# Records sorted on TensorE with one-hot products; degrees as a stage with all 224 unit scatters beside it

### What is the reference?

```python
row, col = (edge_index[0], edge_index[1])          # src, dst
deg = jax.ops.segment_sum(ew_sl, row_sl, num_segments=N)
dinv = jnp.where(deg > 0, jax.lax.rsqrt(deg), 0.0)
norm = dinv[row_sl] * ew_sl * dinv[col_sl]
xw = h6_all @ W
msgs = xw[col_sl] * norm[:, None]
h7 = jax.ops.segment_sum(msgs, row_sl, num_segments=N) + b
```

### What does the change do?

The count by `src` and `rank` go, and `sort_edges` (`so`) takes their place. It again walks 16 blocks of 2 x 3328 edges (two halves). Each block and half is sorted for itself: the prefix sum starts at 0, the records of one node tile are padded to whole runs of 4, TensorE turns the positions into columns, and VectorE makes from each position two one-hot matrices, `pick_lo` (128 wide) and `pick_hi` (28 wide), multiplies the latter by the three values of the edge, and TensorE's products put the three values at their sorted place. ScalarE copies them out. So 32 sorts leave 7 x 128 units each, a unit being 4 records of 12 bytes. GpSimd scatters whole units, 128 with each instruction: 32 x 7 = 224 instructions. All of them stand beside the degrees, and none beside a later stage (the calls there find nothing left). The zeros are written beside `so`, in 32 transfers on ScalarE's queue. With the padding, the second graph layer walks 434 blocks in 482 steps in place of 416 in 464; the first is as it was.

```diff
+RUN = 4
+SORTS = HALVES * RANK_BLOCKS
+UNITS = -(-(RANK_LEN + TILES * (RUN - 1)) // (RUN * P))
+HIGH = UNITS * RUN
+FIELDS = 3
+BATCH = RANK_COLS // 2
+REC1_ROWS = SORTS * UNITS * RUN * P
+MOST1 = EDGES + SORTS * TILES * (RUN - 1)
+BLOCKS1 = -(-MOST1 // WIDTH)
+STEPS1 = MOST1 // WIDTH + TILES
...
+def sort_edges(c, name, ids, consts, vals, sorted_, dest, tab, beside=None):
...
+            def count_runs(k):
                 u = k % 2
                 dve.wait_ge(loaded[k % B], 16 * HALVES * (k // B + 1))
+                if k >= 2:
+                    dve.wait_ge(placed, k - 1)
+                nc.vector.tensor_scalar(hit[:, u], ids_b[:, k % B], bucket[:, 0:1], None, ALU.is_equal).then_inc(hits, 1)
+                dve.wait_ge(hits, k + 1)
+                nc.vector.tensor_tensor_scan(run[:, u], unit[:], hit[:, u], 0.0, ALU.mult, ALU.add).then_inc(scanned, 1)
+                dve.wait_ge(scanned, k + 1)
+                nc.vector.tensor_scalar(runs_i[:, 0, k:k + 1], run[:, u, RANK_LEN - 1:RANK_LEN], float(RUN - 1), None, ALU.add).then_inc(numbered, 1)
+                dve.wait_ge(numbered, 3 * k + 1)
+                nc.vector.tensor_scalar(runs_i[:, 1, k:k + 1], runs_i[:, 0, k:k + 1], RUN.bit_length() - 1, None,
+                                        ALU.arith_shift_right).then_inc(numbered, 1)
+                dve.wait_ge(numbered, 3 * k + 2)
+                nc.vector.tensor_copy(runs[:, k:k + 1], runs_i[:, 1, k:k + 1]).then_inc(numbered, 1)
+
+            def put(k):
+                u = k % 2
+                dve.wait_ge(based, k + 1)
+                nc.vector.tensor_copy(first[:, k:k + 1], pu[u][:, 0:1])
+                nc.vector.tensor_scalar(before_first[:, k:k + 1], pu[u][:, 0:1], float(RUN), -1.0, ALU.mult, ALU.add).then_inc(based_kept, 1)
+                dve.wait_ge(based_kept, k + 1)
                 if k >= 1:
+                    dve.wait_ge(positioned, k)
+                nc.vector.scalar_tensor_tensor(place[:], run[:, u], before_first[:, k:k + 1], hit[:, u], ALU.add, ALU.mult).then_inc(placed, 1)
+
+            def split_positions(k):
...
+                nc.vector.scalar_tensor_tensor(hi[:], part[:, 0], float(RUN), part[:, 1], ALU.mult, ALU.add).then_inc(split, 1)
+                dve.wait_ge(split, 4 * k + 4)
+
+            def pick(k):
+                for b in range(4):
+                    h, c0, n, v = b // 2, b % 2 * BATCH, k * 4 + b, b % 2
+                    if n >= 2:
+                        dve.wait_ge(multiplied, n - 1)
+                    cols = slice(c0, c0 + BATCH)
+                    nc.vector.tensor_tensor(pick_hi[:, v], node_ids[:, 0:HIGH].unsqueeze(1).broadcast_to([P, BATCH, HIGH]),
+                                            hi[:, h, cols].unsqueeze(2).broadcast_to([P, BATCH, HIGH]), ALU.is_equal).then_inc(weighted, 1)
+                    nc.vector.tensor_tensor(pick_lo[:, v], node_ids[:, 0:P].unsqueeze(1).broadcast_to([P, BATCH, P]),
+                                            lo[:, h, cols].unsqueeze(2).broadcast_to([P, BATCH, P]), ALU.is_equal)
+                    dve.wait_ge(weighted, n + 1)
+                    j = h * (COLS // HALVES) + k * RANK_COLS + c0
+                    nc.vector.tensor_tensor(moved[:, v], pick_hi[:, v].unsqueeze(2).broadcast_to([P, BATCH, FIELDS, HIGH]),
+                                            vals[:, :, j:j + BATCH].rearrange("p f c -> p c f").unsqueeze(3).broadcast_to([P, BATCH, FIELDS, HIGH]),
+                                            ALU.mult).then_inc(picked, 1)
+
+            for k in range(K + 2):
+                if k < K:
+                    count_runs(k)
+                if 1 <= k <= K:
+                    put(k - 1)
                 if k >= 2:
+                    split_positions(k - 2)
+                    pick(k - 2)
+
...
+            for k in range(K + 2):
+                if k < K:
+                    pe.wait_ge(numbered, 3 * k + 3)
+                    if k >= 2:
+                        pe.wait_ge(based_kept, k - 1)
+                    nc.tensor.matmul(pu[k % 2][:, 0:1], consts["within"][:], runs[:, k:k + 1], start=True, stop=True).then_inc(based, 1)
+                if 1 <= k <= K:
+                    q = k - 1
+                    pe.wait_ge(placed, q + 1)
+                    if q >= 2:
+                        pe.wait_ge(split, 4 * (q - 2) + 1)
+                    for n in range(RANK_COLS):
+                        last = nc.tensor.matmul(pp[q % 2][:, n * HALVES:(n + 1) * HALVES], place[:, n * P:(n + 1) * P], halves[:], start=True, stop=True)
+                    last.then_inc(positioned, 1)
+                if k >= 2:
+                    q = k - 2
+                    for b in range(4):
+                        h, v = b // 2, b % 2
+                        pe.wait_ge(picked, q * 4 + b + 1)
+                        if v == 0 and q >= 1:
+                            pe.wait_ge(copied, (q - 1) * 2 + h + 1)
+                        for n in range(BATCH):
+                            last = nc.tensor.matmul(ps[h][:, 0:FIELDS * HIGH], pick_lo[:, v, n],
+                                                    moved[:, v, n].rearrange("p f q -> p (f q)"),
+                                                    start=v == 0 and n == 0, stop=v == 1 and n == BATCH - 1)
+                        last.then_inc(multiplied, 1)
+            pe.wait_ge(small_done, 4)
+            nc.tensor.matmul(pu[0][:, 0:1], consts["before"][:], tot[:, 0:1], start=True, stop=True).then_inc(product, 1)
+            pe.wait_ge(small_done, 8)
+            nc.tensor.matmul(pu[1][:, 0:K], consts["leap"][:], end[:, 5], start=True, stop=True).then_inc(product, 1)
+            pe.wait_ge(leapt, 1)
+            for k in range(K):
+                pe.wait_ge(reached, k + 1)
+                if k >= 2:
+                    pe.wait_ge(kept, k - 1)
+                for j in range(UNITS):
+                    last = nc.tensor.matmul(pp[k % 2][:, j * HALVES:(j + 1) * HALVES], ge[:, k % 2, j * P:(j + 1) * P], leap[:, k], start=True, stop=True)
+                last.then_inc(sent, 1)
...
-                for j in range(UNROLL):
+                for j in range(UNITS):
                     pool.indirect_dma_start(
-                        out=self.rec1, out_offset=bass.IndirectOffsetOnAxis(ap=stage[:, u, j, 0:1], axis=0),
-                        in_=stage[:, u, j, 1:1 + REC1], in_offset=None,
-                    ).then_inc(gone[u], 16)
...
-            tile_ids(c, a["src"], a["dst"], ids_src, ids_dst, rec0, rec1, posrec, a["src_cols"], a["dst_cols"], a["ew_cols"])
+            tile_ids(c, a["src"], a["dst"], ids_src, ids_dst, rec0, vals, a["src_cols"], a["dst_cols"], a["ew_cols"])
             with ExitStack() as ctx_o:
                 check = OrderCheck(c, ctx_o, a["dst"], ones, unsorted)
-                count(c, "cd", ids_dst, consts, tab[0], base[0], beside=check.beside)
-            count(c, "cs", ids_src, consts, tab[1], base[1])
-            rank(c, "rk", ids_src, consts, base[1], posrec, ident, pos_flat)
-        scatter = RecordScatter(c, ctx, posrec, rec1)
-        with ExitStack() as ctx_z:
-            zeros = c.sb(ctx_z, "zeros", [P, CHUNKS0 * D // 4], FP32)
+                count(c, "cd", ids_dst, consts, tab[0], beside=check.beside)
+            zeros = c.sb(ctx_c, "zeros", [P, CHUNKS0 * D // 16], FP32)
             zeroed = c.nc.alloc_semaphore(name="fill_zeroed")
-
-            filling = Prefetch(c, "fill", [(xs[i].rearrange("(p r) d -> p (r d)", p=P)[:, j * n * D // 4:(j + 1) * n * D // 4],
-                                            zeros[:, 0:n * D // 4])
-                                           for i, n in enumerate((CHUNKS0, CHUNKS1)) for j in range(4)], after=(zeroed, 1))
-
-            def while_counting(block):
+            filled = c.nc.alloc_semaphore(name="fill_filled")
+
+            def fill(block):
                 @block.gpsimd
                 def _(pool):
                     pool.memset(zeros[:], 0.0).then_inc(zeroed, 1)
-                filling.both(block)
-                scatter.part(block, "dg", 12)
-            degrees(c, posrec, dinv, dinv_row, ident, consts, beside=while_counting)
+
+                @block.scalar
+                def _(act):
+                    act.wait_ge(zeroed, 1)
+                    for x, n in zip(xs, (CHUNKS0, CHUNKS1)):
+                        rows_of = x.rearrange("(p r) d -> p (r d)", p=P)
+                        for j in range(16):
+                            act.dma_start(rows_of[:, j * n * D // 16:(j + 1) * n * D // 16], zeros[:, 0:n * D // 16]).then_inc(filled, 16)
+
+            def fill_done(block):
+                @block.gpsimd
+                def _(pool):
+                    pool.wait_ge(filled, 16 * 32)
+            sort_edges(c, "so", ids_src, consts, vals, sorted_, dest, tab[1], beside=lambda b: (fill(b), fill_done(b)))
+        scatter = UnitScatter(c, sorted_, dest, rec1)
+        with ExitStack() as ctx_d:
+            first = len(c.live)
```

(128 more changed lines are left out.)

367 lines of the change are left out of this document (213 added, 154 removed).

### What did one profiled run look like?

How to read it: one execution, slowest core, us unless ns; L and a number is a source line. 1 busy time by engine, 2 the same in 40 slices (tenths; PEclk the granted TensorE clock), 3 DMA queues, 4 the chain that set the end, 5 groups by cost and what they waited for, 6 DMA issues and landing times. The chain is left out here.

```text
span 5181.9 us, 76277 instructions
## 1 busy us (share of the span) xinstructions
PE 3314.0 (64%) x17759; PEld 2452.4 (47%) x17760; DVE 2280.2 (44%) x4824; ACT 575.2 (11%) x1772; POOL 2819.6 (54%) x2875
## 2 busy tenths in 40 slices
PE   0166814777777778514996006666666699928992
PEld 0015812444444445414995004444444499928992
DVE  5898915665656654421432234444444442120112
ACT  0030001000000003101331000000000043412330
POOL 0005876777777766666777757777777600030004
PEclk9978956999999999657998557777777799969996
DMA  6624005444444432453231363333333321151114
GB/s 168 145 68 169 1 2 151 134 134 134 134 134 135 134 100 56 120 191 92 71 71 43 106 196 106 106 107 106 107 106 107 102 89 55 48 170 40 36 36 156
DMA packets 507566, 540.13 MB, mean 104 GB/s; under 512 B 204310, under 2 KB 433799, under 8 KB 505927
## 3 DMA queue, kind: packets, MB, share of 16 engines
q0 software_dynamic: 120608, 258.52, 16.9%
q1 hardware_dynamic: 257373, 195.68, 14.4%
q10 hardware_dynamic: 129514, 85.10, 5.2%
HBM read 422.43 MB, written 116.55 MB: 104 GB/s over the span
## 5 line engine op out<-in xcount | busy, mean ns | idle before, releaser
L1304 PE MATMUL e_pa<-e_rows,e_pick 128*128 x1856 | 703.3, 530 | 637.3 <-DVE e_pick L1256 625.0
L1451 POOL DMA_INDIRECT rec<-sr_stage x832 | 903.7, 1086 | 287.8 <-issue 246.0
L1232 POOL DMA_INDIRECT e_rows<-y,e_rec x832 | 788.7, 948 | 292.7 <-issue 213.8
L1232 POOL DMA_INDIRECT e_rows<-xn,e_rec x832 | 792.3, 952 | 267.5 <-issue 230.2
L1304 PEld LDWEIGHTS e_pa<-e_rows,e_pick 128*128 128x128 f32 x1856 | 441.0, 259 | 899.4 <-issue 837.4
L1304 PE MATMUL e_pa<-e_msg,e_pick 128*128 128x256 f32 x1856 | 526.1, 406 | 239.9 <-DVE e_msg L1252 238.5
L1304 PEld LDWEIGHTS e_pa<-e_msg,e_pick 128*128 128x128 f32 x1856 | 315.8, 190 | 439.1 <-issue 354.6
L1256 DVE TENSOR_SCALAR e_pick<-node_ids,e_rec 128x128 f32 x928 | 285.1, 378 | 509.1 <-SPq L1195 458.2
L1798 PE MATMUL x_po<-w,x_ht 128*128 x1744 | 402.9, 379 | 0.0
L1248 DVE TENSOR_TENSOR e_pick<-node_ids,e_rec 128x256 f32 x464 | 196.9, 424 | 385.5 <-SPq L1195 314.6
L1293 PE MATMUL e_pe<-w_edge,e_attr 64*128 64x256 f32 x1856 | 327.7, 430 | 19.6 <-DMA e_attr<-in_attr_pairs 19.6
(11 more groups left out here) (237 smaller groups left out, 4672.7 us busy)
## 6 DMA issues: line engine op xcount, KB each, us to landing
e_attr<-in_attr_pairs ACTq DMA_DIRECT2D x464, 64.0 KB
x_x<-xs SPq DMA_DIRECT2D x162, 128.0 KB
ys<-x_y ACTq DMA_DIRECT2D x162, 128.0 KB
xs<-zeros SPq DMA_DIRECT2D x4, 3392.0 KB, 23.7
cd_ids<-ids_dst SPq DMA_DIRECT2D x32, 416.0 KB, 10.2
cs_ids<-ids_src SPq DMA_DIRECT2D x32, 416.0 KB, 10.0
rk_ids<-ids_src SPq DMA_DIRECT2D x32, 416.0 KB, 5.5
rec<-sr_stage POOLq DMA_INDIRECT x832, 2.1
```

Source lines behind the costliest of these rows:

```text
L1232: pool.indirect_dma_start(out=rows[:, u, k], out_offset=None, in_=table, in_offset=bass.IndirectOffsetOnAxis(ap=rb[:, u, k, row_word:row_w ...
L1304: last = nc.tensor.matmul(pa[u % 2][:, 0:D], pick[:, u, k], moving, start=k == 0, stop=k == PAIR - 1)
L1451: pool.indirect_dma_start(out=self.rec1, out_offset=bass.IndirectOffsetOnAxis(ap=stage[:, u, j, 0:1], axis=0), in_=stage[:, u, j, 1:1 + RE ...
```

### What were the times without the change?

| what | us |
|---|---|
| time, median of 3 (lowest, highest) | 5183.45 (5178.41, 5183.89) |
| the profiled execution: time, span | 5183.7, 5181.9 |
| count by `src` (`cs`), from the first load to the end of its table | 136.6 to 214.5 |
| `rank`, from its first load to the next stage's first work | 215.3 to 432.7 |
| `dg`: VectorE and TensorE end in the slice | 660 to 680 |
| `dg`: the last scatters end in the slice | 780 to 800 |
| `e0`: from the slice 860 to the slice | 1900 to 1920 |
| `o0`: TensorE ends in the slice; its last scatters in | 2080 to 2100; 2140 to 2160 |
| `x0`: TensorE ends in the slice; the next stage's data move from | 2780 to 2800; 2900 to 2920 |
| `e1` begins in the slice | 3080 to 3100 |
| busy: TensorE, VectorE, ScalarE, GpSimd | 3314.0, 2280.2, 575.2, 2819.6 |

### Faster or slower?

Run time went up by 5.8%.

The changed kernel takes 5479.91 us (median of 3, 5478.03 to 5481.07) against 5183.45: a ratio of 1.0575, 95% interval 1.0551 to 1.0599. The profiled execution spans 5479.3 us. The forecast was 5285 us in 5225 to 5345: the direction came, the size did not.

What follows compares the result with a forecast made beforehand. VectorE was taken to bound the ordering stages, GpSimd's descriptor work the scatters and its gathers the second graph layer. 215 + 20 - 175 + 47 = +107 us, trimmed slightly for overlap, gave 5285 us, range 5225 to 5345.

Steps and rivals of the forecast that it cites:

- 215 were forecast: Sort stage `so`: takes 215 us more than the two stages it replaces, all on the path.
- Direction, "slower": Whole kernel: slower than before, chance 0.90, against 0.03 for within 0.2% and 0.07 for faster by over 0.2%.
- The stage's 510 us: Sort stage `so`: some 510 us, with 28 us a block, 450 us for 16, and about 45 us for other work.
- TensorE's 78 small products a block fit beneath: Sort stage `so`: TensorE's 78 products a block hide under VectorE's 28 us a block, adding no time.
- About 45 us: Sort stage `so`: unit destinations, 16 short rounds between VectorE and TensorE, and the step table add about 45 us.
- The scatters beside the degrees: Stage `dg`: about 108 scatters go beside 230 us of degrees, the other 116 take 147 us more; +20 us.
- The tails given back: Stretches where only scatters ran: 110 us behind `x0`, 40 behind `o0`, about 25 in `ln0`, `g0`, `c0` and elsewhere; -175 us.
- 36 more gathers in the second graph layer: Second graph layer: GpSimd stays saturated at 1.30 us a gather; 18 more blocks are 36 gathers, +47 us.
- The rival "the one-hot batches run at twice the rate": Sort on VectorE: saves 110 us; with scatters hidden, 145 more, about 5030 us; faster by over 0.2% had chance 0.07.

### Why was the prediction wrong in size, and what was right?

The cause of the outcome first. The forecast was 5285 us, the kernel took 5479.91 against 5183.45 before. It is slower because the new sort costs more on the path (+399 us up to the first work of the degrees, against the count and `rank` which it replaces) than the scatter tails that fall away give back (-175 us). Of the 399 us, 215 were forecast, for VectorE's work in the main. The other 184 us are for the most part, some 160, TensorE at 1.2 GHz: with its products of 2 and 84 moving columns the sort never raises the clock, each of a block's 156 records takes 0.216 us, 33.7 us a block and 38.7 with what TensorE waits at the block's head, and VectorE, which needs 27.9, waits for it. Shown by the run in which only the 528 two-column products got 128 moving columns: the kernel took 5319.91 us in place of 5479.91, and the 84-column products, not altered, fell from 0.216 to 0.117 us a record.

Where those 160 us lie can be read off the two traces: the span from the first block's places to the last's shrinks from 547.6 to 433.6 us (-114), the stretch from the last block's places to the first destinations from 65.2 to 40.2 (-25), and the destinations from 42.9 to 24.6 (-18).

Point by point:

- Direction, "slower": right. VectorE's work in the sort was rightly sized: a prefix sum of 7.09 us, places in 3.69 and four one-hot batches of 3.5 us, with the small steps 27.9 us a block without its waits, against 28 forecast. The stage's 510 us were more than their parts, though: 450 for 16 blocks and 45 behind them are 495, and the 15 on top had no reason given. The trace has some 22 us ahead of the first block's places (137 to 159 us).
- "TensorE's 78 small products a block fit beneath": this is the step that failed. It counted products and gave them no duration. Two facts that the trace of the kernel before shows were passed over. A float32 product leaves two records, so the block has 156; and these cost 0.117 us only at 2.4 GHz (18 us a block, which does fit) but 0.216 at 1.2 (33.7, which does not). The forecast named no level of the clock for the stage, and no way in which the kernel could end slower than its range.
- "About 45 us" for the destinations and the table behind the blocks: low for the same reason. From the first destinations to the end of the stage it took 59.6 us at the slow pace and 37.3 at the fast one; the destinations alone are 42.9 and 24.6 of that.
- The scatters beside the degrees (stage `dg`), 2.1 us each while VectorE is busy (105 in 221 us) and 1.27 alone: the prices were right. The stage took 385.7 us where 377 were forecast, +30 for +20; the stage behind it, `ln0`, which has no scatters any more, gave back 12, more than the few us allowed for. That the two together make +18 is in part luck.
- The tails given back, in which only scatters ran, 175 us: right in the main, -174.6 from the first layer's gathers to the second's. From the last work of the stage `x0` to the next stage's it went from 110 to 3 us, and behind `o0` from 49 to 4, which is near the 110 and 40 forecast. Some 12 us came another way, from work in `o0` and `g0` that ran slower beside scatters (65 to 60 and 74 to 67 us). The 12 us of `ln0` had been counted in the 175 and came in the row before.
- 36 more gathers in the second graph layer, +47 us: right, +49.
- The rival "the one-hot batches run at twice the rate": they did not; 1664 elements took 1.89 us, close to the pace taken, 2048 in 2.29.

With the clock repaired the kernel would have stood inside the forecast range: 5318.64 us with all of the sort's products 128 columns wide, and 5319.91 with only the two-column ones widened. The sort then takes some 532 us (it starts near 137 us, and the first one-hot matrix of the degrees at 672.1 follows its end by 3), 22 more than forecast. VectorE still waits for TensorE's products once in a block there, 37.6 us in 13 blocks, so they did not fit wholly beneath even then; each block's first position products still run at 0.50.

Open: why the clock stayed up through the 84-column products but did not rise in them, and whether the starting level of the sort matters beyond its first block. The runs show only at which products the clock stood, rose and fell.

### What carries over to other kernels?

Before a new stage is put "beneath" another engine, give its TensorE work a duration at both levels of the clock, from rows: count records, not calls in the code (two for each float32 product), and take the pace of a stretch at 0.50 as well (0.216 against 0.117 us here). A TensorE that is busy 20 of 20 us may still be slow; the test is the pace of a record, not the busy share. Here the clock fell in TensorE's pause at each block's head, and what mattered was which products came right behind it: widening those from 2 to 128 moving columns left their price at the slow pace as it was, and the kernel took 160 us less (18 of them from the destinations' products, widened in the same run), while widening the later ones alone gave 59.

### What did the runs show of the hardware that was not expected?

- Ahead of the first entry in its record the granted clock reads 1.00, whatever it is. In the changed kernel that lasted to 841.7 us, over a stage that ran at 1.2 GHz; in the kernel before, the first entry lies at 238.5 us. In both it is a rise.
- Against 128 stationary columns, 2 and 84 moving columns cost the same at the slow pace (0.216 us a record), as do 84 and 128 at the fast one (0.117). So up to these widths the moving columns do not set it. That loading the 128 stationary columns does is a reading which no run here tests: the degrees' products, with 49 stationary and 128 moving columns, also took 0.117 us. The Trainium skill, page "TensorE: Matmul & The Clock Gate", section "LDWEIGHTS (loading the stationary operand)", says that the loading time goes by the number of stationary columns; by that rule, the trace agrees for the load records, which in the changed kernel last 125 ns for 49 columns (`dg_pd`) and 193 ns for 128 (`x_ph`), both means at the fast clock, and 333 ns for 128 in the sort.
- In the changed kernel TensorE was busy without a break for 20 us and more at a time, and the clock did not rise (windows of 300 to 320 and 780 to 800 us: 95 records in 20 us each), while it did rise within the 52 records of a block's position products once these had 128 moving columns.
- Added work can pay for itself: 288 more products of 128 stationary and 512 moving columns left the kernel at 5475.77 us against 5479.91, since the clock then rose in each block; the same number with one stationary column cost 143 us.
- A scatter instruction costs GpSimd the same for 128 units of 48 bytes as for 128 records of 16 bytes: 2.1 us beside a busy VectorE and 1.27 us alone.
